# Graph 2's far mask built between the expert steps of layer 0, and its scatters issued earlier with two groups in flight

## The diff under test

The stage `m2` and its function are removed. The expert stage now also turns the mask: in its last eight turns (12 to 19) TensorE transposes one quad after each hidden block (four in a turn) and one after each output tile (five in a turn). ScalarE reads each quad out of one PSUM bank as `relu(1 - count)` in bfloat16, and VectorE multiplies each finished panel by the constant. The output ring has three banks where it had four. SyncE waits, after the store of turn 10, until all scatters have landed, and then loads panels into a ring of four.

The scatters are divided anew: 64 in `l0g_agg` (24 before), 16 in `l0g_end` (12), 18 in `l0f_ln` (12) and 158 in `l0f_moe` (208). In `l0g_agg` and `l0f_moe` two groups of eight may now be in flight where it was one. The removed function stands in full above.

```diff
@@ -508,99 +507,6 @@
-def mask_and_degrees(nc, tag, table, nt, gt, far, ident, degree, beside=None):
...
@@ -1005,7 +911,7 @@
                           allow_small_or_imprecise_dtypes=True).then_inc(places_set, 1)
                 filling.run(pool, start, filling.n, landed_groups, 2)
                 scatter, first, last = nexts
-                scatter.run(pool, first, last)
+                scatter.run(pool, first, last, None, 2)
 
             @block.scalar
             def _(act):
@@ -1996,37 +1902,81 @@
 
 
 
-def experts_apart(nc, tag, fm, n_e, w1, b1, w2, b2, parts, besides):
+def experts_and_mask(nc, tag, c, fm, n_e, w1, b1, w2, b2, parts, table, far, filling):
 
 
 
     half, chunk, m_all = G1 * P // 2, G1 * P, 2 * KD
     turns = [(g, e) for g in range(T // G1) for e in range(n_e)]
+    steps, mask_from, n_panel, nq = m_all + G1, 12, 4, T2 // 4
+    table2 = table[0:N2 * N2, 0].rearrange("(r n) -> r n", n=N2)
+
+    def slots_until(i):
+
+        return 0 if i < mask_from else min(T2 * nq, (i + 1 - mask_from) * steps - (m_all if i + 1 == len(turns) else 0))
+
+    def panels_until(i):
+
+        return slots_until(i) // nq
+
     with Scope(nc, tag) as s:
         hid = s.sb("hid", [P, 2, m_all, chunk])
         part = s.sb("part", [P, 2, G1, D])
+        panel = s.sb("panel", [P, n_panel, T2, P])
+        mask = s.sb("mask", [P, n_panel, N2], BF16)
+        unit = s.sb("unit", [P, 1])
         ph = s.ps("ph", [P, 2, 2, 512])
-        py = s.ps("py", [P, 4, 512])
-        with stage(nc, tag, "hid_ps", "hid_ready", "y_ps", "y_read", "part_out0", "part_out1") as (
-                block, hid_ps, hid_ready, y_ps, y_read, part_out0, part_out1):
+        py = s.ps("py", [P, 3, 512])
+        pt = s.ps("pt", [P, 512])
+        with stage(nc, tag, "hid_ps", "hid_ready", "y_ps", "y_read", "part_out0", "part_out1", "unit_set", "all_landed",
+                   "quad_ps", "quad_read", "masked", *[f"panel_in{k}" for k in range(n_panel)],
+                   *[f"mask_out{k}" for k in range(n_panel)]) as (block, *sems):
+            (hid_ps, hid_ready, y_ps, y_read, part_out0, part_out1, unit_set, all_landed, quad_ps, quad_read,
+             masked) = sems[:11]
+            panel_in, mask_out = sems[11:11 + n_panel], sems[11 + n_panel:]
             part_out = [part_out0, part_out1]
 
             @block.gpsimd
             def _(pool):
-                for scatter, start, end in besides:
-                    scatter.run(pool, start, end)
+                pool.memset(unit[:], 1.0).then_inc(unit_set, 1)
+                scatter, start, end = filling
+                scatter.run(pool, start, end, None, 2)
+                pool.sem_inc(all_landed, 1)
 
             @block.sync
             def _(sp):
+                def load_panel(u):
+                    if u >= n_panel:
+                        sp.wait_ge(quad_ps, (u - n_panel + 1) * nq)
+                    sp.dma_start(panel[:, u % n_panel], table2[:, u * P:(u + 1) * P].rearrange("(t p) d -> p t d", p=P)
+                                 ).then_inc(panel_in[u % n_panel], 16)
+
+                def store_mask(u):
+                    sp.wait_ge(masked, u + 1)
+                    sp.dma_start(far[u * P:(u + 1) * P, :], mask[:, u % n_panel, :]).then_inc(mask_out[u % n_panel], 16)
+
+                loaded = 0
                 for i, (g, e) in enumerate(turns):
                     sp.wait_ge(y_read, (i + 1) * G1)
                     sp.dma_start(parts[:, g * G1:(g + 1) * G1, e, :], part[:, i % 2]).then_inc(part_out[i % 2], 16)
+                    if i == mask_from - 2:
+                        sp.wait_ge(all_landed, 1)
+                    if i >= mask_from - 2:
+                        while loaded < min(T2, panels_until(i) + n_panel):
+                            load_panel(loaded)
+                            loaded += 1
+                    for u in range(panels_until(i - 1), panels_until(i)):
+                        store_mask(u)
                 for b in range(2):
                     sp.wait_ge(part_out[b], 16 * len(turns) // 2)
+                for k in range(n_panel):
+                    sp.wait_ge(mask_out[k], 16 * T2 // n_panel)
 
             @block.tensor
             def _(pe):
-                def hidden(i):
+                n_quad = 0
+
+                def hidden(i, with_mask):
                     g, e = turns[i]
                     for m in range(m_all):
                         n = i * m_all + m
@@ -2038,24 +1988,44 @@
                                 last = pe.matmul(ph[:, n % 2, j, 0:half], w1[:, e, k, m * P:(m + 1) * P], fm[:, k, at:at + half],
                                                  start=(k == 0), stop=(k == KD - 1))
                         last.then_inc(hid_ps, 1)
-
-                hidden(0)
+                        if with_mask:
+                            turn_quad()
+
+                def turn_quad():
+                    nonlocal n_quad
+                    if n_quad < T2 * nq:
+                        u, q = divmod(n_quad, nq)
+                        if q == 0:
+                            pe.wait_ge(panel_in[u % n_panel], 16 * (u // n_panel + 1))
+                        if n_quad:
+                            pe.wait_ge(quad_read, n_quad)
+                        for j in range(4):
+                            last = pe.transpose(pt[:, j * P:(j + 1) * P], panel[:, u % n_panel, 4 * q + j, :], c.ident[:])
+                        last.then_inc(quad_ps, 1)
+                        n_quad += 1
+
+                hidden(0, False)
                 for i, (g, e) in enumerate(turns):
                     if i + 1 < len(turns):
-                        hidden(i + 1)
+                        hidden(i + 1, i >= mask_from)
                     pe.wait_ge(hid_ready, (i + 1) * m_all)
                     for tt in range(G1):
                         n = i * G1 + tt
-                        if n >= 4:
-                            pe.wait_ge(y_read, n - 3)
+                        if n >= 3:
+                            pe.wait_ge(y_read, n - 2)
                         for k in range(m_all):
-                            last = pe.matmul(py[:, n % 4, 0:D], hid[:, i % 2, k, tt * P:(tt + 1) * P], w2[:, e, k, :],
+                            last = pe.matmul(py[:, n % 3, 0:D], hid[:, i % 2, k, tt * P:(tt + 1) * P], w2[:, e, k, :],
                                              start=(k == 0), stop=(k == m_all - 1))
                         last.then_inc(y_ps, 1)
+                        if i >= mask_from:
+                            turn_quad()
 
             @block.scalar
             def _(act):
-                for i, (g, e) in enumerate(turns):
+                n_quad = 0
+
+                def bend(i, with_mask):
+                    g, e = turns[i]
                     if i >= 2:
                         act.wait_ge(y_ps, (i - 1) * G1)
                     for m in range(m_all):
@@ -2063,6 +2033,28 @@
                         act.wait_ge(hid_ps, n + 1)
                         act.activation(hid[:, i % 2, m, :].rearrange("p (j n) -> p j n", j=2), ph[:, n % 2, :, 0:half], ACT.Gelu,
                                        bias=b1[:, e, m:m + 1]).then_inc(hid_ready, 1)
+                        if with_mask:
+                            read_quad()
+
+                def read_quad():
+                    nonlocal n_quad
+                    if n_quad < T2 * nq:
+                        u, q = divmod(n_quad, nq)
+                        if q == 0 and u >= n_panel:
+                            act.wait_ge(mask_out[u % n_panel], 16 * (u // n_panel))
+                        act.wait_ge(quad_ps, n_quad + 1)
+                        act.activation(mask[:, u % n_panel, q * 512:(q + 1) * 512], pt[:], ACT.Relu, bias=unit[:, 0:1], scale=-1.0
+                                       ).then_inc(quad_read, 1)
+                        n_quad += 1
+
+                act.wait_ge(unit_set, 1)
+                bend(0, False)
+                for i in range(len(turns)):
+                    if i + 1 < len(turns):
+                        bend(i + 1, i >= mask_from)
+                    if i >= mask_from:
+                        for tt in range(G1):
+                            read_quad()
 
             @block.vector
             def _(dve):
@@ -2072,7 +2064,11 @@
                     for tt in range(G1):
                         n = i * G1 + tt
                         dve.wait_ge(y_ps, n + 1)
-                        dve.tensor_tensor(part[:, i % 2, tt, :], py[:, n % 4, 0:D], b2[:, e, :], ALU.add).then_inc(y_read, 1)
+                        dve.tensor_tensor(part[:, i % 2, tt, :], py[:, n % 3, 0:D], b2[:, e, :], ALU.add).then_inc(y_read, 1)
+                    for u in range(panels_until(i - 1), panels_until(i)):
+                        dve.wait_ge(quad_read, (u + 1) * nq)
+                        dve.tensor_scalar(mask[:, u % n_panel, :], mask[:, u % n_panel, :], FAR, None, ALU.mult
+                                          ).then_inc(masked, 1)
 
 
```

(10 more changed lines are left out.)

## What the kernel has to compute

```python
def _forward(x, edge_index, W_gat, att_src, att_dst, b_gat, ln_gamma, ln_beta, W1, b1, W2, b2):
    ...
    h = (x_flat @ W_gat).reshape(M, HEADS, NUM_EXPERTS)
    ...
    e = jax.nn.leaky_relu(a_src[src] + a_dst[dst], negative_slope=0.2)
    e_max = jax.ops.segment_max(e, dst, num_segments=M)
    ee = jnp.exp(e - e_max[dst])
    denom = jax.ops.segment_sum(ee, dst, num_segments=M)
    alpha = ee / (denom[dst] + 1e-16)
    msg = h[src] * alpha[:, :, None]
    agg = jax.ops.segment_sum(msg, dst, num_segments=M).reshape(M, HEADS * NUM_EXPERTS) + b_gat
    ...                                   # scores, top 2, softmax: the gate g
    for ei in range(NUM_EXPERTS):
        ...
        hh = jax.nn.gelu(x @ W1[ei] + b1[ei], approximate=False)
        out = out + g[..., None] * (hh @ W2[ei] + b2[ei])
    return out
```

## Where the time went without the edit

| what | value |
|---|---|
| measured time, median of 3 | 5727.16 us (5726.8 to 5732.77) |
| profiled execution: its own time, and its span | 5724.42 us, 5722.7 us |
| TensorE busy over the span | 4286.9 us (75%) |
| VectorE, ScalarE, GpSimd busy | 3255.9, 2151.0, 1232.7 us |
| `l0g_agg`: last mask operation of VectorE starts | 838.52 us |
| `l0g_end`: first operation of VectorE starts | 845.06 us |
| `l0f_ln`: first operation of VectorE starts | 870.26 us |
| `l0f_moe`: first matmul starts, and the last addition of a bias by VectorE | 894.3 us, 1241.26 us |
| graph 2's scatters in `l0g_agg`, `l0g_end`, `l0f_ln`, `l0f_moe` | 24, 12, 12, 208 |
| GpSimd's last scatter in `l0g_end` starts, in `l0f_ln`, in `l0f_moe` | 866.89 us, 890.03 us, 1206.4 us |

### One profiled run, no edit

One profiled execution on the slowest core, in us unless ns is written; L12 is line 12 of the kernel. 1 busy time (PEld: TensorE's weight loads), 2 busy tenths in 40 slices (PEclk: granted clock), 3 DMA queues, 4 the chain that ended last, 5 costly groups with the idle time before them and its releaser, 6 DMA issues. The chain is left out here.

```text
span 5722.7 us, 59877 instructions
## 1 busy us (share of the span) xinstructions
PE 4286.9 (75%) x18528; PEld 2837.8 (50%) x18528; DVE 3255.9 (57%) x6338; ACT 2151.0 (38%) x4165; POOL 1232.7 (22%) x1470
## 2 busy tenths in 40 slices
PE   1253958984884968789995899998597596988567
PEld 1142746763113757667773223223476465666366
DVE  8644642115977469712116898995797245453523
ACT  5101332123881045522221887887355111111222
POOL 1477756622210011000001212110110210000052
PEclk9976978995887989989997998999799698989788
DMA  9202632144544645400001443442453334553186
GB/s 376 77 1 76 229 127 57 38 123 148 166 125 161 218 147 202 103 25 0 0 0 73 156 157 124 159 157 85 147 191 115 113 110 158 167 166 121 67 255 206
DMA packets 456791, 733.36 MB, mean 128 GB/s; under 512 B 114001, under 2 KB 255694, under 8 KB 449724
## 3 DMA queue, kind: packets, MB, share of 16 engines
q1 hardware_dynamic: 410012, 690.18, 36.7%
q0 software_dynamic: 30096, 19.30, 1.2%
q10 hardware_dynamic: 16400, 20.48, 1.0%
HBM read 587.26 MB, written 147.21 MB: 128 GB/s over the span
## 5 line engine op out<-in xcount | busy, mean ns | idle before, releaser
L1398 PE MATMUL l2g_a_agg_acc<-all_x,l2g_a_h 128*65 128x512 f32 (+1 forms) x1400 | 643.9, 584 | 22.7 <-ACT l2g_a_agg_flat L1423 21.1
L400 POOL DMA_INDIRECT table<-first_count,first_cell x416 | 424.1, 1019 | 319.6 <-issue 294.8
L1496 DVE SCALAR_TENSOR_TENSOR all_x<-all_x,l2g_a_agg_counts 128x512 f32<-128x512 f32 (+1 forms) x700 | 404.8, 626 | 115.2 <-ACT all_x L1446 114.6
L1435 ACT ACTIVATE l2g_a_agg_z<-l2g_a_agg_z 128x512 f32<-128x512 f32 (+1 forms) x700 | 344.3, 538 | 139.6 <-PE l2g_a_agg_z L1378 114.7
L1446 ACT ACTIVATE all_x<-l2g_a_agg_z 128x512 f32<-128x512 f32 (+1 forms) x700 | 353.3, 567 | 0.1
L886 PE MATMUL l3g_agg_acc<-l3g_agg_halves,l3g_agg_exact 128*128 128x512 f32 x1250 | 307.0, 401 | 52.9 <-DVE l3g_agg_exact L939 48.0
L1990 DVE SCALAR_TENSOR_TENSOR all_x<-l1f_moe_py,l1f_gate,all_x 128x256 f32 x200 | 96.8, 484 | 438.5 <-PE l1f_moe_py L1947 438.5
L1398 PEld LDWEIGHTS l2g_a_agg_acc<-all_x,l2g_a_h 128*65 128x65 f32 x1400 | 169.8, 144 | 284.4 <-issue 204.5
L1974 ACT ACTIVATE l1f_moe_hid<-l1f_moe_ph,l1f_vec 128x640 f32<-128x640 f32 x160 | 141.5, 884 | 415.6 <-PE l1f_moe_ph L1961 415.6
L1633 PE MATMUL l1g_gat_agg_acc<-l1g_gat_h,l1g_gat_agg_p 128*128 128x257 f32 x1250 | 281.8, 385 | 21.0 <-DVE l1g_gat_agg_p L1722 14.2
L886 PEld LDWEIGHTS l3g_agg_acc<-l3g_agg_halves,l3g_agg_exact 128*128 128x128 f32 x1250 | 239.5, 193 | 116.3 <-DVE l3g_agg_exact L939 48.9
(11 more groups left out here) (793 smaller groups left out, 9015.8 us busy)
## 6 DMA issues: line engine op xcount, KB each, us to landing
l3g_agg_counts<-table SPq DMA_DIRECT2D x250, 320.0 KB, 3.4
l2g_a_agg_counts<-table SPq DMA_DIRECT2D x300, 256.0 KB, 4.4
table<-counting_eye_rows SPq DMA_DIRECT2D x25, 1600.0 KB, 38.2
l0g_agg_counts<-table SPq DMA_DIRECT2D x125, 320.0 KB, 3.9
l1g_agg_counts<-table SPq DMA_DIRECT2D x125, 320.0 KB, 3.5
l2g_a_agg_mask<-far SPq DMA_DIRECT2D x50, 800.0 KB, 4.4
l1g_gat_agg_counts<-table SPq DMA_DIRECT2D x150, 256.0 KB, 4.1
l2g_b_agg_counts<-table SPq DMA_DIRECT2D x150, 256.0 KB, 4.0
```

The lines of the kernel that those rows point to most:

```text
L400: pool.indirect_dma_start(self.table, bass.IndirectOffsetOnAxis(ap=self.cell[:, b, p:p + 1], axis=0), self.count(b, p), None, bounds_check ...
L1398: pe.matmul(to, rhs(t, r * per + h), p[:, u % n_p, 0:n], start=(t == 0), stop=(t == nt - 1), skip_group_check=True).then_inc(summed, 1)
L1435: act.activation(z[:, u % nz, 0:n], z[:, u % nz, 0:n], ACT.Relu, scale=1.0 - SLOPE).then_inc(bent, 1)
L1496: dve.scalar_tensor_tensor(out=w, in0=w, scalar=1.0, in1=counts[:, b % n_counts, 0:n], op0=ALU.min, op1=ALU.mult).then_inc(weighted, 1)
```

## A guess before measuring

TensorE, busy for 170 of 170 us, was taken to set the expert stage's pace. The sum 80.4 - 42 - 26 - 2 gave a gain of about 10 us: 5717 us, range 5702 to 5732 us.

## On the chip

Change in run time: -0.19%.

The changed kernel takes 5716.33 us (median of 24 executions, 5703.32 to 5732.0), against 5726.98 us of the kernel before (24 executions). The ratio is 0.9981 with a 95% interval from 0.9974 to 0.9988, so it is faster by 0.19%, some 11 us.

A forecast was written before the change was run, and what follows sets the result against it.

The forecast's parts named there:

- The mask stage leaves the path: Between the expert stage and the attention's first matmul: removing the stage that turns the mask takes 80.4 us off the path.
- TensorE pays for the quads: In the expert stage: at about 0.13 us a transpose, the 64 quads put some 34 to 37 us on TensorE.
- One PSUM bank for all quads and ScalarE's read of it: In the expert stage: ScalarE reads a quad in 0.64 us; waits of 0.1 to 0.2 us at many quads, 5 to 8 us.
- GpSimd ends the 64 scatters near 862 us, and the next stage starts 19 us later: In the aggregation: at about 1.35 us each, 64 scatters end near 862 us; the next stage starts some 19 us later.
- The stage before the layer norm pays 4 us and the layer norm 3 us: After the aggregation: four more scatters in the next stage and six more in the layer norm add about 4 and 3 us.
- The first quad waits 2 us for its panel: In the experts: 158 scatters end some 207 us in, the first quad is wanted about 213 us in; 2 us added.
- The slower outcome that I allowed for: Aggregation scatters at 1.6 us reach 878 us, quads wait another 25 us: about 5748 us; slower by over 0.2% had chance 0.07.

## Review

### Why the prediction was right, and which steps of it were off

The measured gain is about 11 us because the removal of the mask stage, 79 us from the last expert output to the attention's first matmul, is mostly paid back in two places. The expert stage grows from 346.9 to 380.6 us, since the mask's 64 quads (four 128x128 transposes each) go onto TensorE, which was busy for 170 of 170 us there. And the experts begin 30.1 us later, since GpSimd must finish the table early enough, and its earlier scatters now set the end of three stages. With one group of scatters in flight in place of two, the last early scatter and the next stage both came 16.2 us later, and the kernel took 5757.37 us. With only the new division of the scatters the kernel took 5759.82 us, against 5724.91 us of the kernel before beside it (ratio 1.0061); with the mask in the experts but the old division it took 5739.38 us (1.0022), because TensorE then stood 54.58 us waiting for its first panel. Neither half gains alone; together they took 5716.33 us.

The total, forecast at 5717 us, came out at 5716.33. Step by step:

- **The mask stage leaves the path: 80.4 us.** Right. The stretch in question shrank from 85.24 to 6.13 us, 79.1 us.
- **TensorE pays for the quads: 34 to 37 us.** The mechanism was right, the size was off. A quad of four transposes costs 0.44 us between matmuls, so 64 cost 28 us. I had divided the recorded duration of eight transposes (1.03 us), which gives 33 us for 256 of them, not 34 to 37, and which includes an end that overlaps what follows: a quad's record lasts 0.60 us here, but its neighbour starts after 0.44. With two transposes a quad instead of four the period fell from 2.17 to 1.94 us, and the stage by 11.3 us.
- **One PSUM bank for all quads and ScalarE's read of it cost 5 to 8 us of small waits at many quads.** This step failed as it was put. The quads did not wait for the bank one after another; TensorE stood once, for 2.85 us, because ScalarE waited 5.03 us for a mask buffer whose store had been issued behind three panel loads. That turn was 4.4 us longer. The reads of 0.69 us fit under the next tile's matmuls. With 28 and 4.4 us, and 1.3 us that fit a start at a lower granted clock (0.60 where it was 0.79), the stage grew by 33.7 us, not by 42.
- **GpSimd ends the 64 scatters near 862 us, and the next stage starts 19 us later.** The end was right (861.85 us, 1.37 us a scatter). The start of the next stage was mis-sized: it came at 868.60 us, 23.5 us later, since 6.75 us passed after the last scatter, where I had reckoned with 2.
- **The stage before the layer norm pays 4 us and the layer norm 3 us.** Right: 3.9 and 2.7 us.
- **The first quad waits 2 us for its panel.** It did not wait. The last scatter ended 202 us into the stage, and the first quad came at 221 us, where I had put them at 207 and 213. In the two kernels in which TensorE did wait (old division, one group in flight), its first quad started 7.2 to 7.3 us after the last scatter's end; here it started 18.7 us after it. So some 11 us were to spare, by an estimate enough to leave one group of eight scatters (8 x 1.28 = 10 us) to the experts and to end the aggregation that much earlier. No run tried this.
- **The slower outcome that I allowed for, with 1.6 us a scatter and 25 us of late panels, 5748 us.** It did not come about with two groups in flight. With one group in flight it did, nearly as described: 16.2 us more in the aggregation, a wait of 24.31 us for the first panel, and 5757.37 us.

The two misses had opposite signs, 8 us too much for the experts and 4 us too little for the early stages, which is part of why the sum is so close. By stages the forecast was a gain of 10.4 us, and up to the attention's first matmul the profiled executions have 79.1 - 33.7 - 30.1 = 15.3. The medians differ by 10.7 us (the interval is 6.9 to 14.9 us). That this is so near to the forecast is in part luck.

From that matmul to the end nothing was changed, and that part took 4396.2 us in the profiled execution before and 4412.2 in the one after. It took 4396.8 us with only the new division, and, with the mask in the experts, 4410.1 with the old division, 4403.2 with two transposes a quad and 4406.2 with one group in flight. So single executions differ there by more than the whole effect. The medians point one way, though. Less the position of that matmul they leave 4400.5 us before and 4401.8 with only the new division, but 4405.1, 4404.7, 4404.3 and 4405.2 us for the four kernels with the mask in the experts. So these seem to lose some 3 to 5 us behind the changed stages. The attention itself is no longer: from its first matmul to the first load of the stage after it, it took 409.1 us before and 404.1 to 408.7 in these four. The cause is open, and each position comes from one execution.

### What to carry to other kernels

Moving work from a stage of its own onto a full engine is worth the stage's length less what the work costs on that engine, taken from start to start of its neighbours and not from recorded durations. Then ask what the moved work needs earlier than before: here a table that another engine fills, and filling it earlier cost 30 us, as much as the moved work itself. Where two changes depend on each other, each alone can lose (here +35 us for the earlier scatters and +14 us for the moved transposes) while together they gain 11.

### What the runs showed of the hardware that was not expected

A stage that ended on GpSimd's scatters was followed late by the next one. After the 64th scatter in the aggregation, VectorE resumed 6.75 us later (861.85 to 868.60 us), and with one group in flight it was again 6.75 us (878.00 to 884.75 us). After the next stage's last scatter VectorE resumed 2.56 us later (895.10 to 897.66 us). What makes the difference is open.

TensorE's clock came up on transposes alone. In the removed stage of the kernel before, the granted clock was 0.50 from 1252 to 1256 us and 1.00 from 1260 to 1276 us, and TensorE did nothing but transposes there, 96 from 1252 to 1276 us.

Granted clocks differ from execution to execution in a stage that was not changed. In the experts of layer 1 the stretch from the first to the last matmul on the stage's input lasted 533.2 us in the profiled execution before, at a mean granted clock of 0.99, and 542.4 us in the changed kernel's at 0.98. It was 539.4 us (0.98) with only the new division and with one group in flight, and 545.9 us (0.97) with the old division and with two transposes a quad. The windows of the kernel before, of the changed one and of the one with the old division:

```profile
2481.00:3014.00 533.00, 520.45 (x2063) 392.53 (x2063) 100.85 (x211) 138.86 (x157) 2.85 (x4) 0.99 0.00 0
```

```profile
2464.00:3006.00 542.00, 529.44 (x2063) 397.38 (x2063) 100.82 (x211) 138.67 (x157) 2.84 (x4) 0.98 0.00 0
```

```profile
2488.00:3034.00 546.00, 533.45 (x2065) 399.54 (x2065) 100.86 (x211) 138.85 (x157) 2.67 (x4) 0.97 0.00 0
```

The engine does the same 2063 or so matmuls, with no transfers to speak of, and is busy nearly throughout in all three. The times of the whole kernel go with it: three executions of the changed kernel with a mean granted clock of 0.878 took 5721.2 to 5732.0 us, two with 0.883 took 5703.3 and 5708.4 us. A change worth 0.2% has to be read from stages or from many executions, not from one span.
